# Column sums shared out in every key tile, and softmax statistics of a second attention taken per four key tiles

### Which function is being tuned?

```python
# layer 0
scores = jnp.einsum('bcn,bcm->bnm', theta, phi)
att = jax.nn.softmax(scores, axis=-1)
y = jnp.einsum('bnm,bcm->bcn', att, g)
o = jnp.einsum('bcn,oc->bon', y, Wo) + bo[None, :, None]   # + x
...
# layer 1
attn = jnp.einsum('bnd,bdm->bnm', q, k)
attn = jax.nn.softmax(attn, axis=-2)
out = jnp.einsum('bcm,bnm->bcn', v, attn)                   # + x
```

### What does the change do?

In the second pass each tile but the first gives the last 64 of each 384 columns of one of its two units to the array, the units taking turns; before, every fourth tile gave 128 of 384 in both. In the last stage the statistics are kept for groups of four tiles (one, one, two at the start and two, one, one at the end). The minimum, sum and reciprocal are made once per group on VectorE; GpSimd makes the differences, the products and the weights; the exponential of the differences is one instruction per group. The row of `p1` slots grows from three to six, pieces come later and by a computed list, and a flush stands at the start of a tile instead of behind chunk 7.

```diff
-    QZ = BANK - QW
-    ZE = 4
+    QZ = (BANK - QW) // 2
...
-    P_RING, X_RING = 3, 2
-    GROUP = 4
-    KEPT = 2 * GROUP
+    X_RING = 2
+    P_EARLY, P_LATE = 2, 4
+    P_RING = P_EARLY + P_LATE
+    KEPT = 8
-    FILL_AT = ((1, 5), (1, 8), (2, 1), (2, 3))
-    FLUSH_AT = 7
+    GT1 = 4
+    GROUPS = [range(0, 1), range(1, 2), range(2, 4)] + [range(t, t + GT1) for t in range(GT1, T - GT1, GT1)]
+    GROUPS += [range(T - 4, T - 2), range(T - 2, T - 1), range(T - 1, T)]
+    FLUSHES = [range(t, t + GT1) for t in range(0, T, GT1)]
+    FLUSH_AT = {min(tiles.stop + GT1, T - 2): i for i, tiles in enumerate(FLUSHES[:-1])}
+    READY = 6
+    FILL_AFTER, at = {}, 0
+    for t in range(T - 1):
+        ready = GROUPS[GROUP_OF[t]].stop * NJ + READY
+        for piece in range(len(PIECES)):
+            at = max(at + (2 if piece < len(PIECES) - 1 else 3) if ready < (T - 4) * NJ else at + 1, ready)
+            if at < T * NJ:
+                FILL_AFTER[divmod(at, NJ)] = (t, piece)
...
         def by_array(g):
-            return g % (2 * T) // 2 % ZE == ZE - 1
+            t, h = divmod(g % (2 * T), 2)
+            return t > 0 and t % 2 == h
...
-                        mm = nc.tensor.matmul(ps[D * q:D * q + D, 6 + g % 2, QW:BANK], ones[:, :],
+                        mm = nc.tensor.matmul(ps[D * q:D * q + D, 6 + g % 2, QW:QW + QZ], ones[:, :],
...
-            def factors(t):
...
-                nc.scalar.activation(st[:, EE:EE + NJ], st[:, NM:NM + NJ], ACT.Exp,
-                                     bias=st[:, MIN:MIN + 1], scale=-1.0).then_inc(m_exp, 1)
+            def factors(i):
+                act.wait_ge(m_diff, i + 1)
+                f = factor[:, i % 2, 0:len(GROUPS[i]), :]
+                nc.scalar.activation(f, f, ACT.Exp).then_inc(m_exp, 1)
...
+            def group_min(i):
+                n = len(GROUPS[i])
+                dve.wait_ge(t_max, GROUPS[i].stop * NJ)
+                nc.vector.tensor_reduce(least[:, i % 2, 0:n], negm[:, i % 2, 0:n, :], AX.X, ALU.min).then_inc(m_min, 1)
+            def invert(i):
...
+                nc.vector.reciprocal(inv[:, i % 2, 0:n], tile_sum[:, i % 2, 0:n]).then_inc(m_inv, 1)
-            def inverse(t):
...
-                nc.vector.tensor_tensor_reduce(out=st[:, ES:ES + NJ], in0=st[:, EE:EE + NJ], in1=st[:, SS:SS + NJ],
-                                               scale=1.0, scalar=0.0, op0=ALU.mult, op1=ALU.add,
-                                               accum_out=st[:, SUM:SUM + 1]).then_inc(m_sum, 1)
...
+            def inverse(i):
+                n = len(GROUPS[i])
+                dve.wait_ge(m_scaled, i + 1)
+                nc.vector.tensor_reduce(tile_sum[:, i % 2, 0:n], scaled[:, i % 2, 0:n, :], AX.X, ALU.add).then_inc(m_sum, 1)
+                invert(i)
...
-                if j == NJ - 1:
-                    dve.wait_ge(t_max, (t + 1) * NJ)
-                    nc.vector.tensor_reduce(st[:, MIN:MIN + 1], st[:, NM:NM + NJ], AX.X, ALU.min).then_inc(m_min, 1)
-                if t and j == 1:
-                    inverse(t - 1)
+                if j == NJ - 1 and t == GROUPS[GROUP_OF[t]].stop - 1:
+                    group_min(GROUP_OF[t])
+                if t and j == 1 and n == 0:
+                    inverse(GROUP_OF[t] - 1)
...
-            def weigh_v(t):
...
-                for j in range(OWN_CHUNKS):
-                    ins = nc.gpsimd.tensor_scalar(vw[:, t % KEPT, j, :], vT[:, t * C:(t + 1) * C],
-                                                  st[:, EE + j:EE + j + 1], st[:, INV:INV + 1], ALU.mult, ALU.mult)
+            def differences(i):
...
+                nc.gpsimd.tensor_tensor(factor[:, s, 0:n, :], least[:, s, 0:n].unsqueeze(2).broadcast_to((128, n, NJ)),
+                                        negm[:, s, 0:n, :], ALU.subtract).then_inc(m_diff, 1)
+            def scale_sums(i):
...
+                nc.gpsimd.tensor_tensor(scaled[:, s, 0:n, :], factor[:, s, 0:n, :], ssum[:, s, 0:n, :], ALU.mult)\
+                    .then_inc(m_scaled, 1)
+            def weigh_v(i):
...
+                nc.gpsimd.tensor_tensor(
+                    vw[:, at:at + n, :, :],
+                    vT[:, tiles.start * C:tiles.stop * C].rearrange("p (t d) -> p t d", d=C).unsqueeze(2)
+                    .broadcast_to((128, n, OWN_CHUNKS, C)),
+                    weight[:, 0:n, :].unsqueeze(3).broadcast_to((128, n, OWN_CHUNKS, C)), ALU.mult).then_inc(vw_done, 1)
```

More of the change, by code:

```diff
@@ L102, in attention_kernel @@
     JW = 2 * BANK
-    P_RING, X_RING = 3, 2
-    GROUP = 4
-    KEPT = 2 * GROUP
+    X_RING = 2
+    P_EARLY, P_LATE = 2, 4
+    P_RING = P_EARLY + P_LATE
+    KEPT = 8
     PIECES = [(k, c) for k in range(OWN_BLOCKS) for c in range(2)]
-    FILL_AT = ((1, 5), (1, 8), (2, 1), (2, 3))
     PW1 = BANK // 2
-    FLUSH_AT = 7
     BUFFERS = 3
+    GT1 = 4
+    GROUPS = [range(0, 1), range(1, 2), range(2, 4)] + [range(t, t + GT1) for t in range(GT1, T - GT1, GT1)]
+    GROUPS += [range(T - 4, T - 2), range(T - 2, T - 1), range(T - 1, T)]
+    NG = len(GROUPS)
+    GROUP_OF = {t: i for i, tiles in enumerate(GROUPS) for t in tiles}
+    assert T % GT1 == 0 and KEPT % GT1 == 0
+    FLUSHES = [range(t, t + GT1) for t in range(0, T, GT1)]
+    NF = len(FLUSHES)
+    FLUSH_OF = {t: i for i, tiles in enumerate(FLUSHES) for t in tiles}
+    FLUSH_AT = {min(tiles.stop + GT1, T - 2): i for i, tiles in enumerate(FLUSHES[:-1])}
[7 more added lines that the diff above has]
+                FILL_AFTER[divmod(at, NJ)] = (t, piece)
     SLOTS = []
-    for t in range(T + 1):
-        for j in range(NJ if t < T else 0):
+    for t in range(T):
+        if t in FLUSH_AT:
+            SLOTS.append(("flush", FLUSH_AT[t], 0))
+        for j in range(NJ):
             SLOTS.append(("scores", t, j))
[L118 to L121, removed]
+    SLOTS.append(("flush", NF - 1, 0))
     ctx = ExitStack()
@@ L164, in attention_kernel @@
             vw = sb("vw", [128, KEPT, OWN_CHUNKS, C], F32, l1)
-            stat = sb("stat", [128, 2, 4 * NJ + 3], F32, l1)
+            negm = sb("negm", [128, 2, GT1, NJ], F32, l1)
+            ssum = sb("ssum", [128, 2, GT1, NJ], F32, l1)
+            factor = sb("factor", [128, 2, GT1, NJ], F32, l1)
+            scaled = sb("scaled", [128, 2, GT1, NJ], F32, l1)
+            least = sb("least", [128, 2, GT1], F32, l1)
+            tile_sum = sb("tile_sum", [128, 2, GT1], F32, l1)
+            inv = sb("inv", [128, 2, GT1], F32, l1)
+            weight = sb("weight", [128, GT1, OWN_CHUNKS], F32, l1)
+            with ExitStack() as change:
+                qk_hi = sb("qk_hi", [128, QK_BANKS, QW], F32R, change)
+                qk = sb("qk", [128, H], F32R, change)
+            with ExitStack() as steady:
+                p1_late = sb("p1_late", [128, P_LATE, 2, JW], F32, steady)
         ps = ctx.enter_context(nc.psum_tensor("ps", [128, 8, BANK], F32))
@@ L186, in attention_kernel @@
         t_mm, t_max, t_exp = sem("t_mm"), sem("t_max"), sem("t_exp")
-        m_min, m_exp, m_sum, m_inv, vw_done = (sem(n) for n in ("m_min", "m_exp", "m_sum", "m_inv", "vw_done"))
+        m_min, m_diff, m_exp, m_scaled = (sem(n) for n in ("m_min", "m_diff", "m_exp", "m_scaled"))
+        m_sum, m_inv, m_weight, vw_done = (sem(n) for n in ("m_sum", "m_inv", "m_weight", "vw_done"))
         extra_kept, fill_mm, flush_mm, flush_added, own_added = (sem(n) for n in ("extra_kept", "fill_mm", "flush_mm", "flush_added", "own_added"))
@@ L285, in count, with place, p1 @@
             return sum(s[0] == kind for s in SLOTS[:r + 1])
-        NM, SS, EE, ES, MIN, SUM, INV = 0, NJ, 2 * NJ, 3 * NJ, 4 * NJ, 4 * NJ + 1, 4 * NJ + 2
+        def place(t):
+            return GROUP_OF[t] % 2, t - GROUPS[GROUP_OF[t]].start
+        def p1(t):
+            return p1_early[:, t % P_RING] if t % P_RING < P_EARLY else p1_late[:, t % P_RING - P_EARLY]
         block = ctx.enter_context(nc.Block())
@@ L453, in column_sums @@
                     for q in range(4):
-                        nc.tensor.matmul(ps[D * q:D * q + D, 6 + u, QW:BANK], ones[:, :],
+                        nc.tensor.matmul(ps[D * q:D * q + D, 6 + u, QW:QW + QZ], ones[:, :],
                                          psum_p[:, third % 2, u, q, QW - QZ:QW],
@@ L563, in _ @@
                 if kind == "flush":
[L564 to L570, removed]
+                    tiles = FLUSHES[t]
+                    pe.wait_ge(extra_kept, tiles.stop)
+                    pe.wait_ge(vw_done, GROUP_OF[min(tiles.stop, T - 1) - 1] + 1)
+                    if t == NF - 1:
+                        for n in (T - 2, T - 1):
                             for piece in range(len(PIECES)):
-                                fill(T - 1, piece)
-                        at = (t * GROUP + n) % KEPT
+                                if (n, piece) not in FILL_AFTER.values():
+                                    fill(n, piece)
+                    for n in tiles:
                         for h in range(2):
```

(124 more changed lines are left out.)

15 lines of the change are left out of this document (7 added, 8 removed).

### What did one profiled run look like?

How to read it: one execution, slowest core, us unless ns; L and a number is a source line. 1 busy time by engine, 2 the same in 40 slices (tenths; PEclk the granted TensorE clock), 3 DMA queues, 4 the chain that set the end, 5 groups by cost and what they waited for, 6 DMA issues and landing times.

```text
span 1936.2 us, 27489 instructions; the slowest of 8 cores (1934.3 to 1936.2 us)
## 1 busy us (share of the span) xinstructions
PE 1771.0 (91%) x10214; PEld 887.7 (46%) x10214; DVE 1857.6 (96%) x2167; ACT 1732.0 (89%) x2247; POOL 239.7 (12%) x407
## 2 busy tenths in 40 slices
PE   9999999999999999999999988888888888888887
PEld 6666666654444444444444453333333333333333
DVE  7999999989999999999999989999999999999998
ACT  7898888878888888888888869999999999999998
POOL 3472221000000000000000021111111111111111
PEclk9999999999999999999999999999999999999999
DMA  5000000020000000000000020000000000000000
GB/s 109 1 1 2 1 1 1 1 50 1 1 1 1 1 1 1 2 1 1 1 1 1 1 50 1 1 1 1 1 1 1 1 1 1 1 1 1 0 1 13
DMA packets 12078, 12.40 MB, mean 6 GB/s; under 512 B 504, under 2 KB 10120, under 8 KB 11880
## 3 DMA queue, kind: packets, MB, share of 16 engines
q1 hardware_dynamic: 11944, 10.65, 2.7%
HBM read 2.90 MB, written 0.59 MB: 2 GB/s over the span
## 4 chain that ended last, share of the span: by engine, by line
DVE 31%; PE 13%; ACT 6%; issue 4%; DVEq 0%; ACTq 0%
DVE stat L807 28%; PE ps L428 6%; PE ps L438 5%; ACT ps L717 4%; ACT p_third L717 1%; PE ps L530 1%; DVE stat L839 1%; DVE stat L845 1%; DVE stat L881 1%; DVE z_sb L776 1%; PE ps L443 0%; ACT p L664 0%; PE ps L575 0%; PE ps L513 0%; PE ps L470 0%
## 5 line engine op out<-in xcount | busy, mean ns | idle before, releaser
L807 DVE TENSOR_REDUCE stat<-ps 128x1 f32<-128x1024 f32 x648 | 746.9, 1214 | 11.3 <-PE ps L530 11.1
L664 ACT ACTIVATE p<-ps 128x1536 f32<-128x1536 f32 x432 | 604.5, 1450 | 95.3 <-PE ps L428 88.8
L795 DVE TENSOR_TENSOR psum_p<-p,psum_p 128x1536 f32<-128x1536 f32 (+1 forms) x426 | 661.1, 1616 | 20.2 <-ACT p L664 18.7
L530 PE MATMUL ps<-psd,th 128*128 128x512 f32 x1296 | 472.8, 449 | 138.4 <-ACT ps L717 62.8
L717 ACT ACTIVATE ps<-ps,stat 128x1024 f32<-128x1024 f32 x432 | 470.2, 1088 | 17.4 <-DVE stat L807 17.4
L764 DVE CUSTOM_DVE_ANT_1 absd<-ps,absd 128x920 f32<-128x920 f32 (+1 forms) x360 | 380.4, 1114 | 15.9 <-PE ps L364 13.9
L428 PE MATMUL ps<-th,ph 98*128 98x512 f32 x1296 | 375.2, 422 | 5.2 <-ACT p L664 3.7
L364 PE MATMUL ps<-psd,th 128*128 128x460 f32 (+3 forms) x1440 | 375.3, 399 | 2.8 <-DVE part L764 1.8
L530 PEld LDWEIGHTS ps<-psd,th 128*128 128x128 f32 x1296 | 196.1, 189 | 396.3 <-ACT ps L717 228.8
L618 ACT ACTIVATE absd<-ps 128x920 f32<-128x920 f32 (+1 forms) x360 | 323.8, 939 | 27.0 <-PE ps L364 11.8
L438 PE MATMUL ps<-p,gT 128*32 128x384 f32 x3456 | 334.7, 494 | 2.8 <-ACT z_sb L649 2.0
(11 more groups left out here) (90 smaller groups left out, 605.3 us busy)
## 6 DMA issues: line engine op xcount, KB each, us to landing
psd<-warm SPq DMA_DIRECT2D x3, 1152.0 KB, 14.5
x_sb<-x SPq DMA_DIRECT2D x9, 256.0 KB, 6.4
th<-warm SPq DMA_DIRECT2D x1, 1152.0 KB, 15.3
psd<-qk SPq DMA_DIRECT2D x6, 192.0 KB, 2.9
th<-qk SPq DMA_DIRECT2D x1, 576.0 KB, 6.7
out<-x_sb SPq DMA_DIRECT2D x2, 256.0 KB, 2.2
th<-qk SPq DMA_DIRECT2D x1, 384.0 KB, 4.5
w<-wpack SPq DMA_DIRECT2D x1, 338.0 KB, 9.7
```

The source lines that it names most:

```text
L530: mm = nc.tensor.matmul(buffer(r)[:, c, :], th[:, t * 128:(t + 1) * 128], psd[:, at:at + BANK], start=True, stop=True)
L664: nc.scalar.activation(p0[:, g % P_SLOTS, :], unit(g).rearrange("p a n -> p (a n)"), ACT.Exp)\
L795: nc.vector.tensor_tensor(total, mine, total, ALU.add).then_inc(p_summed, 1)
L807: nc.vector.tensor_reduce(stat[:, t % 2, NM + j:NM + j + 1], buffer(r).rearrange("p a n -> p (a n)"), AX.X, ALU.max, negate=True).then_inc ...
```

### How fast was the old version?

| | before |
|---|---|
| time, median of 3 runs | 1939.0 us (1938.61 to 1939.11) |
| profiled execution: time / span of its slowest core | 1938.0 us / 1936.2 us |
| VectorE busy | 1857.6 us (96%) |
| TensorE matmul busy | 1771.0 us (91%) |
| ScalarE busy | 1732.0 us (89%) |
| GpSimd busy | 239.7 us (12%) |
| chunk maxima (VectorE, 648) | 746.9 us busy, 11.3 us idle before them |
| chunk exponentials into PSUM (ScalarE, 432) | 470.2 us busy, 17.4 us idle before them |
| second pass, additions (VectorE, 426) | 661.1 us busy, 20.2 us idle before them |
| second pass, exponentials (ScalarE, 432) | 604.5 us busy, 95.3 us idle before them |
| granted TensorE clock, mean of each core | 0.994 to 0.996 of full speed |

### Faster or slower?

The edit saved 1.6% of the run time.

The kernel takes 1908.1 us (median of 4 runs, 1907.6 to 1909.6) against 1938.95 us before; the ratio is 0.9842 with a 95% interval of 0.9830 to 0.9854. The forecast was 1922 us with a range of 1908 to 1940 us, so the direction is right, the gain of 31 us is nearly twice the 17 us that were forecast, and the time lies at the very edge of the range.

A forecast was written before the change was run, and what follows sets the result against it. VectorE was taken to pace the last stage, TensorE and VectorE to be nearly full in the second pass. 1939 - 17 (grouped statistics) + 1 (packed pieces) - 1 (second pass) = 1922 us, range 1908 to 1940 us.

The forecast's parts named there:

- Both terms of the forecast: Last stage about 17 us saved by making the statistics once per group; second pass 1 us faster.
- The last stage, VectorE sets the pace: Last stage: VectorE takes 1,024-column maxima one after another, 1.143 us each, with small statistics between; grouping four tiles saves about 17 us.
- The price of one set of statistics, 0.35 us: Last stage, per key tile on VectorE: minimum delays the next maximum 0.08 us, sum with reciprocal 0.27 us.
- the 0.37 us that were forecast: Last stage: VectorE's statistics for a whole group cost about 0.37 us, so four tiles save about 1.03 us.
- GpSimd and ScalarE bring no new wait: Last stage: GpSimd, busy only 239.7 us, has two maxima before the sum; ScalarE loses small exponentials but waits for maxima anyway.
- Pieces packed at the end, 1 us: End of the last stage: the last tiles' pieces are packed one behind each chunk, taking back 1 us.
- The second pass, 1 us faster: Second pass, TensorE and VectorE nearly full: even flow gives up to 7 us over 54 periods, partly lost; put at 1 us.
- the fear of a floor under the narrow matmuls: Second pass on TensorE: if each half-width matmul has a floor, part of the even flow's gain is lost.
- to give the even flow at most 0.13 us in four pairs: Second pass: spreading array units evenly gives back up to 0.13 us in 12.82, 7 us over 54 periods.
- the 0.57 us that were read as the price of two array units: Second pass: array pair took 3.60 us against 3.03 us for the next, so two array units cost at most 0.57 us.
- The slower outcome: Second pass: halved matmuls cost as much as whole ones, 0.57 us more in 54 periods, 31 us: 1953 us; slower 0.11.

### Why was the prediction right in direction and half the size?

The main cause of the 31 us is work taken from the engine that set the pace of the last stage, and next to it an even load in the second pass. With the last stage's change alone the kernel took 1918.0 to 1920.2 us, with the second pass's change alone 1928.9 us, both against 1939 us: 20 and 10 us. Both terms of the forecast were too small, and that 1908.1 us still fell into the range, at its edge of 1908, is luck: two of the four runs took 1907.6 and 1907.7 us.

**The last stage, VectorE sets the pace: right.** It was forecast that the statistics between the maxima are paid by VectorE alone and shrink to a quarter. When the three small instructions were put back in 50 tiles of the changed kernel, on constants, four tiles took 43.08 us instead of 42.09, and cores at the same granted clock of 0.995 took 16 us more.

**The price of one set of statistics, 0.35 us: too small.** It measured 0.48 us: a minimum 0.2 and a sum with reciprocal 0.29. The forecast took the distance from the start of the minimum to the start of the next maximum, 0.08 us. But maxima overlap by 0.085 us when nothing stands between them, and the minimum could only begin 0.03 us after the last maximum had ended, since it reads its result. Both belong to its price. Nor does a group pay the 0.37 us that were forecast: it pays 0.31 us for its sum and reciprocal, and its minimum falls into a wait for TensorE that is there anyway. Four tiles therefore became 1.55 us shorter instead of 1.03, over 16 groups 25 us instead of 16 or 17. The wait's part, 0.12 us a tile, is read from the rows of the two kernels; no run took it away by itself.

**GpSimd and ScalarE bring no new wait: right for VectorE only.** From 1228 us on, the maxima wait for nothing but the flush, as before, and 34 of them stand without a gap behind a group's statistics. ScalarE has a new wait: it stands still for 0.88 us per group until GpSimd has made the products, 15 us in all between 1200 and 1880 us. The wait falls behind the flush, where ScalarE waited as long for VectorE before (15.2 us), and VectorE's own time at a flush is the same in both kernels. But ScalarE is close behind: putting 50 small exponentials back, which the forecast took for free, cost 0.34 us per group, 5 us in all.

**Pieces packed at the end, 1 us: too small.** From the last full group on, a piece stands behind every chunk and 16 maxima take 19.32 us, 1.1 us more than at the old pace, and seven take 8.11 and 8.20 us instead of 8.00: 1.4 us. At the start of the stage maxima waited 1.7 us for scores. This turned 25 us into the 21.6 us that the stage became shorter up to its last minimum. Behind it another 2.3 us were lost, to TensorE's clock and to a flush that now stands behind the last pieces (below), which leaves about 19.

**The second pass, 1 us faster: wrong in size.** It became 10 to 11 us faster. A pair here is the two units of one key tile, from its scores to the next pair's scores. Two steps failed. The first was the fear of a floor under the narrow matmuls. From the first weight load of a pair's products to the next scores it took 1.54 us with a 64-column group, 1.43 us without one, and 1.87 us with two 128-column groups: 0.11 us for 64 columns, 0.22 for 128. Columns set the price, and TensorE had the same work as before. The second was to give the even flow at most 0.13 us in four pairs. It gave 0.26 us (12.82 to 12.56 us), because the 0.57 us that were read as the price of two array units are 0.44 us of columns and one wait of 0.13 us.

Two runs show what even means here. With whole columns in one unit of every second tile, and with the narrow columns in both units of every second tile, pairs of units came out at 3.37 and 3.01 us in turn and the time stayed at 1939.9 and 1939.4 to 1942.4 us. With the narrow columns in one unit of every tile, pairs are all 3.12 to 3.16 us and the time is 1928.9 us. So narrowness alone brings nothing, and neither does taking the two array units apart: each pair must carry the same load. The step between is read from the timelines: behind a short pair of 3.02 us, the second scores of the next pair wait for ScalarE, whose exponentials end 3.80 us after the short pair began (weight loads stand still for 0.30 us, scores take 1.79 us instead of 1.66). TensorE's own work in four pairs is 4 x 3.03 + 0.44 = 12.56 us in both kernels; two such waits of 0.13 us make the 12.82 us of before. No run changed ScalarE's time in this pass.

My own first theory after the result, that VectorE ran dry in the burst, fell: its waits could be brought from 12.7 to 5.5 us in 560 without any gain.

Whether TensorE or VectorE now holds the pairs at 3.14 us stays open. The products and scores of a pair add up to 3.14 us on TensorE (3.03 + 0.11), and ten additions stand in 15.73 us on VectorE without a gap, which is 3.15 us a pair.

**The slower outcome** that was named, halved matmuls at the price of whole ones, did not come about: 0.11 against 0.22 us.

### What carries over to other kernels?

The price of a small instruction between large ones is the distance of the starts of the large ones, less their pace without it. The distance from its own start leaves out the overlap that is lost and the wait for its input. And where two engines hand buffers to each other in a fixed round, share extra work so that every round is alike: the same work in every second round cost 11 us of about 700 here, because what the short rounds saved was lost in the wait behind them.

### What did the runs show of the hardware?

VectorE began a maximum 0.085 us before the one ahead had ended (duration 1.216 us, pace 1.131 us), and a small minimum that needs nothing from it began 0.09 us before its end; one that waits for it began 0.03 us after. The Trainium skill, "VectorE: DVE Perf Modes", section "The DRAIN you can't avoid", says that in a chain of eight copies the semaphore costs nothing extra, and also that an instruction that is not held starts earlier. These rows agree with the second, and put 0.12 us on a minimum that waits.

Eight matmul records of 64 columns, on four groups of 32 output rows, added 0.11 us to a pair, 14 ns each. The Trainium skill, "TensorE: Matmul & The Clock Gate", section "Wait — 56ns, not 53.3ns?", gives a floor of about 25 ns from start to start however narrow a matmul is. By that page eight records would take 0.2 us, an estimate; no such floor shows in what they added here.

TensorE's clock fell at the end of the changed kernel. Stretches of its slowest core (length, busy us of PE, PEld, DVE, ACT and POOL, then the granted clock), and below them the same part of the kernel before:

```profile
1894.00:1898.00 4.00, 1.11 (x9) 0.40 (x8) 2.63 (x9) 2.86 (x7) 0.00 (x0) 0.90 0.00 0
1898.00:1901.00 3.00, 2.89 (x14) 1.71 (x16) 0.75 (x2) 0.00 (x0) 0.00 (x0) 0.50 0.02 5
```

```profile
1926.00:1930.50 4.50, 2.88 (x26) 1.70 (x26) 3.13 (x9) 3.55 (x7) 0.00 (x0) 1.00 0.00 0
1930.50:1933.00 2.50, 2.17 (x20) 1.34 (x20) 1.14 (x4) 0.00 (x0) 0.00 (x0) 1.00 0.00 0
```

TensorE had 1.11 us of work in the 4 us ahead of the last pieces (2.88 us in 4.5 us before), and then ran at 0.50, the 1.2 GHz level. Twelve of the last flush's 16 records, which stood in that stretch before, now come behind the last pieces. Sixteen matmul records of the last pieces took 3.68 us; in the kernel before they took 1.95 us at full clock:

```profile
1898.11 3.68 PE L590 MATMUL ps<-p_late,vw 128*64 128x256 f32 x16 [3.00 <-DVE vw L912]
1901.58 1.92 PE L612 MATMUL ps<-p_extra,vw 128*64 128x128 f32 x16
```

```profile
1928.06 0.82 PE L575 MATMUL ps<-p_extra,vw 128*64 128x128 f32 x12
...
1930.80 1.95 PE L552 MATMUL ps<-p,vw 128*64 128x256 f32 x16 [1.92 <-DVE vw L853]
1932.58 0.39 PE L575 MATMUL ps<-p_extra,vw 128*64 128x128 f32 x4
```

VectorE adds these results to the output. Its last two additions, for the pieces and for the flush, start 6.38 and 8.09 us behind the last minimum instead of 4.65 and 5.26 us: 1.73 us more for the pieces and another 1.1 us for the flush. The way from the last addition to the end is 0.5 us shorter, which leaves the 2.3 us given back behind the last minimum. How much of it is the clock and how much the new order of the flush, no run separates. Other cores differ: before, five of the eight needed 2.40 to 2.72 us for the 16 records of the last pieces, and after the eight needed 2.68 to 3.68 us. At the other end of the stage the clock granted was 0.91 from 1166 to 1186 us and 0.97 and 0.95 from 1206 to 1246 us, where pieces come later than before (in the kernel before it was 1.00 from 1177 us on), and the maxima there waited 0.21, 0.55 and 0.98 us for scores.
